# Rows of si by way of a DRAM scratch and a ScalarE copy, in place of TensorE transposes

**Profile.** The page is one execution under the profiler, slowest core; times in us unless marked ns, Lnnn a source line. Parts: engine busy times, 40 slices in busy tenths (PEclk is TensorE's granted clock), DMA queues, the critical chain, the costliest instruction groups (busy, mean ns, idle before and its releaser), DMA issues.

```text
span 688.6 us, 14854 instructions
## 1 busy us (share of the span) xinstructions
PE 666.3 (97%) x4846; PEld 629.7 (91%) x4846; DVE 444.9 (65%) x1364; ACT 348.3 (51%) x827; POOL 386.9 (56%) x438
## 2 busy tenths in 40 slices
PE   7999999999999999999999999999999999999980
PEld 7899988999899998999889998999989999899970
DVE  3835756767657676477665675676765767645575
ACT  4833383355834377253852638425683437713342
POOL 3797676527783188633875267752778318833301
PEclk9999999999999999999999999999999999999995
DMA  8628215355172523626154371535517262324131
GB/s 300 196 62 285 67 47 170 127 160 190 47 248 88 199 90 120 186 76 228 61 155 149 108 237 50 178 121 160 182 47 248 86 203 86 112 72 131 53 123 61
DMA packets 64731, 94.87 MB, mean 138 GB/s; under 512 B 5440, under 2 KB 31680, under 8 KB 64704
## 3 DMA queue, kind: packets, MB, share of 16 engines
q1 hardware_dynamic: 64000, 93.87, 42.1%
q10 hardware_dynamic: 704, 0.66, 0.4%
HBM read 86.11 MB, written 8.39 MB: 137 GB/s over the span
## 4 chain that ended last, share of the span: by engine, by line
PE 92%; DVE 3%; DMA 2%; ACT 1%; issue 1%; POOL 0%; ACTq 0%; POOLq 0%; DVEq 0%
PE hop L947 9%; PE hop L949 9%; PE hop L948 9%; PE hop L1011 8%; PE hop L1012 8%; PE hop L1013 8%; PE gen L947 7%; PE gen L949 7%; PE gen L948 7%; PE misc L947 2%; PE misc L949 2%; PE misc L948 2%; PE hop L1123 2%; PE si_b L1123 2%; PE si_b L1124 2%; PE hop L1060 2%
## 5 line engine op out<-in xcount | busy, mean ns | idle before, releaser
L394 POOL TENSOR_TENSOR a_lo<-m_unit,a_hi 128x512 fp32r<-128x512 f32 x128 | 163.5, 1295 | 35.1 <-ACT a_hi L529 24.1
L947 PE MATMUL hop<-z_cat,a_hi 128*128 128x256 f32 x512 | 144.8, 283 | 0.0
L949 PE MATMUL hop<-z_cat,a_lo 128*128 128x256 f32 x512 | 144.1, 281 | 0.0
L948 PE MATMUL hop<-z_cat,a_hi 128*128 128x256 f32 x512 | 144.0, 281 | 0.0
L1011 PE MATMUL hop<-y_cat,a_hi 128*128 128x258 f32 x480 | 136.1, 283 | 0.3 <-DVE stage L763 0.3
L1012 PE MATMUL hop<-y_cat,a_hi 128*128 128x258 f32 x480 | 136.0, 283 | 0.0
L1013 PE MATMUL hop<-y_cat,a_lo 128*128 128x258 f32 x480 | 134.3, 280 | 0.0
L466 POOL TENSOR_TENSOR xn<-xw,xn 128x256 f32<-128x256 f32 x64 | 47.1, 737 | 95.1 <-ACT xw L619 95.1
L947 PEld LDWEIGHTS hop<-z_cat,a_hi 128*128 128x128 f32 x512 | 96.4, 188 | 0.0
L948 PEld LDWEIGHTS hop<-z_cat,a_hi 128*128 128x128 f32 x512 | 96.4, 188 | 0.0
L949 PEld LDWEIGHTS hop<-z_cat,a_lo 128*128 128x128 f32 x512 | 96.4, 188 | 0.0
(11 more groups left out here) (180 smaller groups left out, 1498.5 us busy)
## 6 DMA issues: line engine op xcount, KB each, us to landing
m_unit<-adjT_dram SPq DMA_DIRECT2D x128, 256.0 KB, 5.2
stage<-adj_dram SPq DMA_DIRECT2D x128, 256.0 KB, 4.3
stage<-xT_dram SPq DMA_DIRECT2D x32, 256.0 KB, 4.2
xn<-x_dram SPq DMA_DIRECT2D x16, 512.0 KB, 4.6
out_dram<-v_sb SPq DMA_DIRECT2D x14, 512.0 KB, 3.3
out_dram<-v_sb SPq DMA_DIRECT2D x4, 256.0 KB, 2.1
xw<-Wk_dram SPq DMA_DIRECT2D x2, 256.0 KB, 7.2
xn<-bk_dram SPq DMA_DIRECT2D x1, 384.0 KB, 8.9
```

The source lines that it names most:

```text
L394: TT(a_lo[:, jt, cols], m_unit[:, u % MR, :], a_hi[:, jt, cols].bitcast(F32), ALU.subtract)\
L947: mm(o, l_hi, r_hi, start=first, stop=False)
L948: mm(o, l_hi, r_lo, start=False, stop=False)
L949: return mm(o, l_lo, r_hi, start=False, stop=last)
```

**Timings so far.**

| what | value |
|---|---|
| time, median of 3 runs | 691.41 us |
| profiled execution: time, span | 690.4 us, 688.6 us |
| mean granted TensorE clock | 0.986 |
| TensorE busy | 666.3 us, 97% |
| VectorE busy | 444.9 us, 65% |
| ScalarE busy | 348.3 us, 51% |
| GpSimd busy | 386.9 us, 56% |
| share of TensorE in the chain that ended last | 92% |
| si transposes on TensorE (L984) | 64, median 272 ns each, pipelined |
| alpha units on VectorE (L730) | 128, mean 739 ns |
| DMA traffic | 94.87 MB, mean 138 GB/s |

**Reference program.**

```python
Xw = X @ Wv + bv
sj = Xw @ aw[:d, 0]
si = Xw @ aw[d:, 0]
e = leaky_relu(sj[:, None, :] + si[:, :, None] + ab[0], negative_slope=0.2)
alpha = A * exp(e)
transition = alpha / (sum(alpha, axis=-1, keepdims=True) + 1e-12)
H = 0; Xk = X
for k in range(3):
    H = H + Xk @ Wk[k] + bk[k]
    Xk = transition @ Xk
x = layernorm(x + relu(H))
# second layer
q, k = split(x @ W_qk.T); v = x @ W_v.T
w = softmax(sum((q @ k.T) / 8 * adj, axis=-1), axis=nodes)
x = layernorm(x + w * v)
```

**Change tried.** In slots with a back, each half of si is stored from `factor` to a DRAM scratch (512 single words), loaded back broadcast to all partitions of `si_row`, and copied by ScalarE into `si_b`. SP issues both stores, then both loads, then the loads of adj units 4 to 11, ahead of the second halves of the output and of x; before, only unit 4 stood ahead of these. ScalarE copies after hop two tiles 0 and 2. VectorE does its alpha units one tile later, and two in place of one at the last tile. The first slot keeps transposes and schedule.

```diff
+        si_row = sb("si_row", [P, NH, HALF])
+        si_dram = nc.dram_tensor("si_dram", (NH, HALF), F32, kind="Internal").ap()
...
-        M_AT_HOP2 = ((0, 1), (2, 3), (4, 5), (6, 7), (8, 9), (10, 11), (12,), (13,))
+        M_AT_FIRST = ((0, 1), (2, 3), (4, 5), (6, 7), (8, 9), (10, 11), (12,), (13,))
+        M_AT_HOP2 = ((), (0, 1), (2, 3), (4, 5), (6, 7), (8, 9), (10, 11), (12, 13))
...
+            def store_si(f, h):
+                sp.wait_ge(factor_done, nth(f, NT, (h + 1) * TPH))
+                sp.dma_start(si_dram[h].rearrange("(n p) -> p n", p=P), factor[:, h * TPH:(h + 1) * TPH, 2],
+                             allow_slow_non_contiguous=True)\
+                    .then_inc(s_si_out[h], 16)
+
+            def load_si(f, h):
+                sp.wait_ge(s_si_out[h], nth(f - 1, 16, 16))
+                sp.dma_start(si_row[:, h, :], si_dram[h:h + 1, :].to_broadcast([P, HALF])).then_inc(s_si_in[h], 16)
...
                     if front and h == 0:
-                        load_adj_a(f, XC)
+                        if back:
+                            for i in range(NH):
+                                store_si(f, i)
+                            for i in range(NH):
+                                load_si(f, i)
+                        for u in range(XC, MR):
+                            load_adj_a(f, u)
                 if front:
-                    for u in range(XC + 1, MR):
-                        load_adj_a(f, u)
...
+            def si_copy(f, h):
+                act.wait_ge(s_si_in[h], nth(f - 1, 16, 16))
+                if h == 0:
+                    act.wait_ge(m_done, nth(f - 1, UNITS, UNITS))
+                    if has_prior(f - 1):
+                        act.wait_ge(w_part_done, nth(f - 2, SU, SU))
+                nc.scalar.copy(si_b[h][:, :], si_row[:, h, :]).then_inc(si_done, 1)
...
                     if front:
+                        if it in (0, 2):
+                            si_copy(f, it // 2)
                         for u in LO_AT_HOP2[it]:
                             a_hi_unit(f, g, back, u)
...
-                        for u in M_AT_HOP2[it]:
+                        for u in (M_AT_HOP2 if back else M_AT_FIRST)[it]:
                             alpha_unit(f, u)
...
                     for nt in range(NT):
-                        if back and nt == NT - 2:
-                            si_rows(f, 0)
                         xw2_tile(f, tail, nt)
...
                         hop2_tile(g, it)
-                        if front and it == 0:
-                            si_rows(f, 1)
```

More of the change, by code:

```diff
@@ L159, in bass_gnn_pair @@
         s_adjs = [sem(f"s_adjs{i}") for i in range(SR)]
+        s_si_out = [sem(f"s_si_out{i}") for i in range(NH)]
+        s_si_in = [sem(f"s_si_in{i}") for i in range(NH)]
         s_xn = [sem(f"s_xn{i}") for i in range(NH)]
@@ L978, in si_rows @@
                 pe.wait_ge(factor_done, nth(f, NT, (h + 1) * TPH))
[L979 to L982, removed]
                 for n in range(TPH):
```

**Predicted.** The prediction took TensorE to bound the kernel where the change acts: 691.4 us less 6.2 us of transposes gives 685.2, plus 0.3 us allowed for small new waits, so 685.5 us, range 683.5 to 690.0.

**Outcome.** The edit cost 7.7% of the run time.

The changed kernel takes 744.89 us, the median of 6 runs (741.87 to 745.84), against 690.87 us for the kernel before in the same runs: ratio 1.0772, 95% interval 1.0751 to 1.0792. It is 54 us slower. The profiled execution took 745.67 us, with a span of 743.9 us.

A forecast was written before the change was run, and what follows sets the result against it.

The forecast's parts named there:

- What the transposes are worth: On TensorE in seven slots with front and back: removing two si halves each, 0.44 us per half, saves 6.2 us.
- The store of the first half of si: In a middle slot: issued at about 305, it lands by 309 to 310, and the row is there by 313 to 315.
- The slack of VectorE's order: In hop two: TensorE needs VectorE's tile 2 result only at tile 4, leaving about 2 us of slack after 313.7.
- The loads of adj units behind the si loads: Units 5 to 11 in a middle slot: start at about 311 to 313, no later than the 312.83 before.
- ScalarE's copies and the VectorE unit added at the last tile: Beside TensorE: two copies per slot, about 0.7 us each, and an extra 0.74 us VectorE unit were taken as no load.
- the sum of the prediction: Whole kernel: 691.4 - 6.2 = 685.2 us, before 0.3 us allowed for small new waits.
- The way to the other side: Single-word store takes 8 us, not 5; seven slots stall about 2.8 us each, kernel about 705 us; slower had 0.11.

**Why the prediction was wrong.**

The prediction was 685.5 us (683.5 to 690.0) with 0.77 for faster; measured were 744.9 us, 54 us slower than before.

- What the transposes are worth (two times 0.44 us in each of seven slots, 6.2 us, all on TensorE's path): right. With a store of 128 pieces of 96 bytes in place of 512 single words, and all else of the change kept, the kernel took 685.36 us, 5.8 us less than before.
- The store of the first half of si, issued at about 305, lands by 309 to 310: this is the step that failed. The store of 512 words of 4 bytes was given 4 to 5 us without a source; no row read from the profile before had a transfer to DRAM in single words. It took 9.1 us from issue to the released load, and the row was there 14 us after the issue. This is the main cause of the 54 us: the same kernel takes 744.9 us with 512 words, 733.5 us with 128 words, 691.1 us with 512 pieces of 24 bytes and 685.4 us with 128 pieces of 96 bytes. In the last two the row loaded back was not si; they were run for their time. The form of the pieces decides: single words are slow, as many pieces of 24 bytes are not. The number counts for less: with a quarter of the words the released wait came after 7.8 us instead of 9.1 and the kernel was 11 us quicker, though its waits at the end of hop two doubled (18.2 us against 9.4). Whether it is the size of a word alone, or also that neighbouring words are written side by side, no run shows.
- The slack of VectorE's order (about 2 us until TensorE notices): right. In a middle slot VectorE stood 4.91 us before its first alpha unit, and TensorE 3.10 us before tile 4 of hop two, 1.8 us less.
- The loads of adj units behind the si loads start no later: wrong, and by the same cause. They started 9.7 us after the last factor (331.24 to 340.92), against 5.2 us before (307.60 to 312.83). The second half of x followed later still (15.6 us after the last factor, against 4.6), GpSimd waited for it, and TensorE waited 9.1 us more at the end of hop two. The order itself is harmless: with the transposes put back and the new order of transfers and VectorE units kept, the kernel took 691.24 us, ratio 1.000.
- ScalarE's copies and the VectorE unit added at the last tile cost nothing that can be seen: both are in the kernel of 685.36 us, where the sum of the prediction was 685.2.
- The way to the other side was named, a store slower than thought, but priced at 705 us. It took the wait alone, 2.8 us per slot. The clock was left out: behind the wait in the middle slot the granted clock was 0.50 for some 6 us and matmuls started 0.21 us apart rather than 0.12. In all, the same 4790 matmuls were busy 26.0 us longer than in the kernel with pieces of 96 bytes (686.0 against 660.0 us). The second wait was left out too; the first came to 24.4 us, 3.5 us per slot, and the store took 9.1, not 8 us.

That the load's wait for the store is the long link is too narrow an explanation: with a load that read another tensor and didn't wait, the kernel took 750.5 us, and that load landed after 15.3 us instead of 5.0. Behind single words the next transfers of the same queue are late, as well as the words' own completion. With the eight adj loads issued directly behind the stores the kernel took 778.2 us. A store issued from another queue than the loads was not tried. What in the transfer engines or the memory makes a single word so slow isn't shown. The packets of a store are recorded within 1 us and the released wait comes 9.1 us after the issue, so most of the time lies behind the recorded packets.

The Trainium skill says in "DMA: Bandwidth & Descriptors", section "Anatomy of one DMA — SWDGE (gpsimd) path", that a transfer's semaphore fires only when the memory has confirmed the last byte, and puts most of a fixed 2 us there, for transfers that GpSimd issues. The stores here are issued by SyncE. The trace agrees in kind, since nothing moved from 333 to 340 while SP waited; the 7.8 and 9.1 us of single words are far above that figure. Its section "Specifications" says that below 512 bytes a transfer reads, modifies and writes. Pieces of 24, of 96 and of 4 bytes are all below that, and only those of 4 took 7.8 to 9.1 us, so that threshold doesn't tell the cases apart.

**What to carry to other kernels.**

Price a transfer by the bytes of its contiguous pieces before its total: a column of single words stored to DRAM took 9.1 us and slowed what was queued behind it, and storing the neighbouring columns along with it, six times the bytes in pieces of 96, let the load go after 1.4 us. That is no finished remedy: the row loaded back there was not si, and a load that picks si out of such a layout was not measured. A detour that takes work from the engine that bounds the kernel has to fit into the slack with its whole chain, issue, completion, load and copy; here 14 us stood against a slack of 2 us past the point where the row was wanted. When a wait on TensorE is priced, add what the lower clock behind it costs: here the matmuls were busy 26 us longer beside 35 us more of idle time, about three quarters as much again.

**What was not expected of the hardware.**

- A store of 128 or 512 single words took 7.8 and 9.1 us (medians) until a wait on it was released; the packets of the 512 were recorded within 1 us, and in a middle slot two such stores 2.8 us apart each took 9.1 us. As many pieces of 24 bytes took 3.1 us, 128 pieces of 96 bytes 1.4 us (medians).
- Transfers issued right behind them on the same queue were held: a 256 KB load took 12.6 to 17.4 us to land against 3.3 to 4.0 behind a store in pieces of 96 bytes, and the issue of eight 256 KB loads took 11.1 to 15.8 us against 4.1 to 4.5.
